# A recommender tower in fp32: the last chunk's sum over d moved to GpSimd, and a ring of three instead of four gram fields

### What does this kernel compute?

```python
def _cin_layer(X0, Xi, W, b):          # W: (128, 39 * Fi), X0: (512, 39, 16)
    Wr = W.reshape(H, F0_, Fi)
    return jnp.einsum('hjk,bjd,bkd->bhd', Wr, X0, Xi) + b[None, :, None]

e = jnp.stack([tbl_f[ids[:, f]] for f in range(39)], axis=1)
Xi, res = e, []
for W, b in ((W0, b0), (W1, b1), (W2, b2)):
    Xi = _cin_layer(e, Xi, W, b)
    res.append(Xi.sum(axis=2))          # sum over the 16 dimensions d
z = jnp.concatenate(res, axis=1)
h = jnp.concatenate([z, dense_ctx], axis=1)
h = jnp.maximum(h @ W_top1 + b_top1, 0.0)
h = jnp.maximum(h @ W_top2 + b_top2, 0.0)
y = h @ W_top3
```

### Which lines change?

The ring goes from four to three slots: `first_split` from 16 to 12, `near` from 23 to 27, `split` from 31 to 35 and `whole` from 8 to 4. The sum over d of the last chunk is taken from VectorE and done by GpSimd in four additions (8, 4, 2 and 1 of 16 dimensions wide), three of them in place on `x1`, placed after the last chunk's first diagonal block.

```diff
-RING = 4
+RING = 3
...
-        z_sums = sem("z_sums")
+        z_sums, z_adds = sem("z_sums"), sem("z_adds")
...
+            def sum_dims_last():
+
+                pool.wait_ge(x1h_ready, CHUNKS)
+                terms, count = x1[:, :].rearrange("p (g d b) -> p g d b", g=GROUPS, d=D), D
+                while count > 2:
+                    count //= 2
+                    pool.tensor_tensor(terms[:, :, 0:count, :], terms[:, :, 0:count, :], terms[:, :, count:2 * count, :],
+                                       ALU.add).then_inc(z_adds, 1)
+                    pool.wait_ge(z_adds, {8: 1, 4: 2, 2: 3}[count])
+                out = z[:, (CHUNKS - 1) * CB:].rearrange("p (g b) -> p g b", g=GROUPS)
+                pool.tensor_tensor(out, terms[:, :, 0, :], terms[:, :, 1, :], ALU.add).then_inc(z_sums, 1)
+
...
+                    if c == CHUNKS - 1 and i == 2:
+                        sum_dims_last()
                     if c == CHUNKS - 1 and i == 3:
                         split_dense()
...
-                                if (g, half) == SUM_DIMS:
+                                if nxt and (g, half) == SUM_DIMS:
                                     sum_dims(c)
```

### What does the profiler show before the change?

How to read it: one execution, slowest core, us unless ns; L and a number is a source line. 1 busy time by engine, 2 the same in 40 slices (tenths; PEclk the granted TensorE clock), 3 DMA queues, 4 the chain that set the end, 5 groups by cost and what they waited for, 6 DMA issues and landing times.

```text
span 652.5 us, 14128 instructions
## 1 busy us (share of the span) xinstructions
PE 619.3 (95%) x2563; PEld 471.9 (72%) x2563; DVE 579.9 (89%) x1230; ACT 548.8 (84%) x1735; POOL 433.0 (66%) x409
## 2 busy tenths in 40 slices
PE   0399999999999999999999999999999999999998
PEld 0157787877787877878787878787777878776573
DVE  0468999999999999999999999999999999999780
ACT  2167989989898989898998989898989889898572
POOL 6779996969696978878686969697885537120000
DMA  7533405041323223150404141322314040000100
GB/s 226 132 98 84 123 12 140 18 129 29 106 53 82 77 54 105 19 140 6 137 17 132 28 115 45 87 71 59 99 26 131 6 134 15 12 2 17 65 0 1
DMA packets 44273, 46.15 MB, mean 71 GB/s; under 512 B 20896, under 2 KB 27264, under 8 KB 44233
## 3 DMA queue, kind: packets, MB, share of 16 engines
q1 hardware_dynamic: 38626, 43.59, 23.6%
q0 software_dynamic: 5120, 1.32, 2.5%
q10 hardware_dynamic: 487, 0.74, 0.4%
HBM read 44.30 MB, written 1.31 MB: 70 GB/s over the span
## 4 chain that ended last, share of the span: by engine, by line
PE 89%; DVE 4%; issue 2%; DMA 2%; POOL 2%; ACTq 0%; DVEq 0%; ACT 0%; SPq 0%
PE ya L509 12%; PE ya L510 12%; PE ya L511 12%; PE yd L509 9%; PE yd L511 8%; PE yd L510 8%; PE acc L485 6%; PE misc L492 5%; PE acc L481 3%; PE acc L480 3%; PE acc L482 2%; DVE chain L632 2%; POOL emb L389 1%; PE yd L583 1%; PE yd L590 1%
## 5 line engine op out<-in xcount | busy, mean ns | idle before, releaser
L758 ACT ACTIVATE prods<-ya,x0t 128x128 f32<-128x128 f32 x1472 | 451.8, 510 | 46.1 <-PE ya L511 45.3
L632 DVE SCALAR_TENSOR_TENSOR chain<-yd,x0t,chain 128x128 f32<-128x128 f32 x768 | 218.1, 342 | 1.8 <-PE yd L511 1.6
L389 POOL DMA_INDIRECT emb<-in_tables,rows x160 | 158.4, 990 | 36.3 <-issue 26.5
L303 POOL TENSOR_TENSOR prod<-tiles,x0a 120x512 f32<-120x512 f32 x105 | 136.8, 1304 | 65.2 <-DMA tiles<-x_rows 61.0
L509 PE MATMUL ya<-w1h,x1h 128*128 128x512 f32 (+1 forms) x384 | 172.4, 449 | 1.1 <-DVE x1l L698 1.1
L510 PE MATMUL ya<-w1l,x1h 128*128 128x512 f32 (+1 forms) x384 | 147.4, 384 | 0.0
L511 PE MATMUL ya<-w1h,x1l 128*128 128x512 f32 (+1 forms) x384 | 147.2, 383 | 0.0
L647 DVE TENSOR_REDUCE x2t<-prods 128x128 f32<-128x1792 f32 x64 | 129.2, 2019 | 2.4 <-DVE chain L632 0.3
L647 DVE TENSOR_REDUCE prods<-prods 128x128 f32<-128x1536 f32 x64 | 111.7, 1745 | 0.0
L509 PE MATMUL yd<-w1h,x1h 128*128 128x512 f32 x256 | 102.1, 399 | 1.9 <-DVE prods L632 1.6
L424 POOL TENSOR_TENSOR prod0l<-prod,prod0h 120x512 fp32r<-120x512 f32 x70 | 91.1, 1302 | 17.7 <-ACT prod0h L767 17.1
(11 more groups left out here) (99 smaller groups left out, 601.2 us busy)
## 6 DMA issues: line engine op xcount, KB each, us to landing
tiles<-x_rows SPq DMA_DIRECT2D x236, 78.0 KB
x0a<-x_rows SPq DMA_DIRECT2D x45, 80.0 KB
emb<-in_tables,rows POOLq DMA_INDIRECT x160
w<-in_w SPq DMA_DIRECT2D x3, 832.0 KB, 10.7
w<-in_w SPq DMA_DIRECT2D x13, 192.0 KB, 2.5
tiles<-x_rows SPq DMA_DIRECT2D x32, 42.0 KB
x<-x_rows SPq DMA_DIRECT2D x16, 78.0 KB
x<-x_rows SPq DMA_DIRECT2D x16, 77.8 KB
```

The lines of the kernel that those rows point to most:

```text
L303: engine.tensor_tensor(prod0[:, i % L0_PRODS, :], tiles[:, slot, :], x0a[:, :], ALU.mult).then_inc(prod0_ready, 1)
L389: pool.indirect_dma_start(emb[:, c % 2, fo * D:(fo + 1) * D], None, a["tables"], bass.IndirectOffsetOnAxis(ap=rows[:, c, fo:fo + 1].bitcas ...
L632: dve.scalar_tensor_tensor(out, product, x, run if step else b1[:, :], ALU.mult, ALU.add).then_inc(yd_used, 1)
L758: mm = act.activation(prods[:, :, slot_of(q) + i], ya[(NA * g + k) % YA][:, i * H:(i + 1) * H], ACT.Copy, scale=turned(c)[:, g * F1 + j:g ...
```

### How long did it take before?

| | |
|---|---|
| median of 3 runs | 654.66 us (653.82 to 654.77) |
| the profiled execution | 654.33 us, span 652.5 us |
| granted TensorE clock, mean | 1.000 |
| TensorE matmul busy | 619.3 us, 95% |
| VectorE busy | 579.9 us, 89% |
| ScalarE busy | 548.8 us, 84% |
| GpSimd busy | 433.0 us, 66% |
| share of the chain of waits: TensorE, VectorE | 89%, 4% |

### What was predicted before the run?

VectorE was taken to bound the last chunk and TensorE the last layer; -1.1 - 0.8 + 0.1 + 0.2 = -1.6 us, from 654.66 to 653.0 us, range 652.2 to 654.1.

### Did it help?

About level: a run takes 0.25% less time than it did.

| | before | after |
|---|---|---|
| median of 13 runs | 654.17 us (653.06 to 656.44) | 652.88 us (651.03 to 654.15) |
| span of the profiled execution | 652.5 us | 650.5 us |
| TensorE, VectorE busy | 619.3, 579.9 us | 619.4, 582.6 us |
| granted TensorE clock, mean | 1.000 | 1.000 |

The ratio of the times is 0.9975 with a 95% interval of 0.9966 to 0.9984: the kernel became faster by a quarter of a percent, 1.6 us (1.0 to 2.2). The medians alone differ by 1.3 us. The two profiled spans differ by 2.0 us, but 0.8 us of that lies ahead of everything that changed: the first VectorE reduction of the last chunk starts at 567.89 us before and at 567.09 us after.

The account below looks back on a forecast made before the run.

Parts of the forecast that it names:

- the ring's part: Last layer: 0.8 us saved by four more split fields, less 0.1 for a late first one and 0.2 for slower pace.
- VectorE sets the pace of the last chunk, so its reduction of 1.19 us is worth 1.1: Last chunk: VectorE works without a gap; rows overlap by about 0.1, so moving the reduction takes 1.1 us off the path.
- GpSimd has room for it: Last chunk: four shrinking additions of about 2 us land in GpSimd's waits of some 7 us for TensorE, delaying nothing.
- Four fields from whole to split save 0.8 us: Last layer, TensorE: whole fields at 0.89 us, split at 0.68; four more split give 4 x 0.21 = 0.8 us less.
- The first split field is 0.1 us late: Last layer: longer rounding and subtraction of the weights, some 0.5 us each, only just fit; 0.1 us allowed.
- The loop through three slots slows the pace to 0.69 us: Last layer: loop of 2.0 us against 2.04 for three fields; with small signalling delay, pace may be 0.69 instead of 0.68.
- the loss of 0.2 us: Last layer: the slower pace of 0.69 us may cost another 0.2 us over 35 fields.
- The feared case: Last layer: three-deep loop takes 2.3 us, 35 fields lose 3 us against 1.9 gained, time 655.8; slower had chance 0.06.
- The milder case: Last layer: ring only eats the split fields' gain, about 653.8 us, within 0.2%; chance of within 0.2% was 0.34.

### Why was the prediction right, and where its terms were off?

**The outcome.** The kernel became faster by 1.6 us (1.0 to 2.2), from 654.17 to 652.88 us by medians, where 1.6 us had been forecast. The main cause is the sum over d of the last chunk, which left VectorE. From the last chunk's first reduction to the first field of the last layer passed 38.70 us before and 37.63 after, and with the sum alone moved (and the ring left at four) 37.62 us and a total 0.9 us (0.3 to 1.6) below before. Shortening the ring adds 0.21 us: the last layer went from 28.21 to 28.00 us, and with the ring alone shortened it took 27.99. Together that is 1.28 us, inside the measured interval and close to the 1.29 us between the medians. So by the traces the forecast gain was 0.3 us too large, nearly all of it in the ring's part, and that it equals the measured 1.6 to the tenth is luck. The forecast time of 653.0 us had luck too: it started from 654.66 us, the median of three runs, 0.5 us above the median of thirteen.

**VectorE sets the pace of the last chunk, so its reduction of 1.19 us is worth 1.1: right.** The part of the step that decided it was that VectorE's rows there follow each other without idle time while TensorE waits for the buffers that VectorE frees: 1.6 us of such waits before, 0.5 after. The measured gain is 1.07 us, less than the row's 1.19, because a row overlaps the next one by some 0.1: the reduction started at 590.20 us and the multiply-add behind it at 591.29. Here the row was worth the 1.09 us from its own start to the next row's start and not its own length.

**GpSimd has room for it: right.** The four additions ran from 566.40 to 568.41 us, 2.0 us as estimated from one subtraction at 1.3 us (of 120x512 elements in the trace, where the forecast said 128x512), and GpSimd's wait for TensorE behind them shrank from 7.43 to 5.47 us. The additions took 0.75, 0.46, 0.32 and 0.25 us while the elements of a partition fell from 256 over 128 and 64 to 32, so in this tree of additions the time did not halve with each level. VectorE's rows beside them kept their length (1.75 us for the reduction in both traces).

**Four fields from whole to split save 0.8 us: mis-sized, it is 0.7.** A whole field is one fp32 product, a split field three fp32r products. The forecast divided the 7.11 us of eight whole fields by eight, 0.89 each. From the first whole field's start to the first split field in the chain pass 7.10 us with eight whole fields and 3.67 with four, so four fields are worth 3.43 and one is worth 0.86; the other 0.24 us is there with either number. Against 0.681 for a split field that is 0.18 us a field, 0.71 for four. The Trainium skill states on its page "FP8 and Floating Point Precision", section "TensorE Precision Notes", that true FP32 takes four passes through the array. The trace nearly agrees: 0.86 us for a whole product of 128x512 against 0.227 for one of the split field's three is a ratio of 3.8. So three products are the cheaper way.

**The first split field is 0.1 us late: it was 0.21.** TensorE now gets to it after four whole fields instead of eight, while VectorE first has a longer subtraction of the weights (3.76 us for 3456 columns instead of 3.22 for 2944) and begins with the gram fields at 608.04 us. Its first low half was ready 0.69 us later, and the third product's weight load waited 0.36 us for it. The field took 0.89 us instead of 0.68. With three slots but eight whole fields it took 0.71, so the late start is gone when VectorE has the time. ScalarE's longer rounding of the weights (3.14 us instead of 2.71) did fit beside the last gram group, as forecast: the stretch before the last layer took 37.63 us with it and 37.62 without.

**The loop through three slots slows the pace to 0.69 us: right, but the loss of 0.2 us was mis-sized, it is 0.3.** The pace was forecast well and its price multiplied wrongly: 0.01 us over 35 fields is 0.35, not 0.2. The gram fields' halves go through the ring's three slots in turn, and a slot can be filled again only when TensorE is done with it. The loop runs from the weight load of a field's third product over ScalarE's rounding (0.65 us later) and VectorE's subtraction (0.67 us later, 0.69 long) to the third product three fields on, which starts at least 0.05 us behind VectorE's end: 2.06 to 2.07 us, against 3 x 0.68 = 2.04 that TensorE needs. The fields behind the first took 0.689 us each. That this is the cause is shown by two runs, one execution of each. With the same three slots and only 31 split fields, so that nothing starts late, the pace was 0.690; with ScalarE let into the high half of a slot one product earlier the pace was 0.681 again, and the last layer took 27.72 us instead of 28.00. VectorE's subtractions were as long there, so it is not their length that sets the pace. Over 34 fields 0.0085 us each makes 0.29 us.

**The ring's sum.** 0.71 - 0.21 - 0.29 = 0.21 us, as the last layer's 28.21 and 28.00 us show, where 0.8 - 0.1 - 0.2 = 0.5 had been forecast. All three terms erred to the same side. The feared case, a loop of 2.3 us that would make the kernel slower, did not come: the loop was 2.07. The milder case, a ring that only eats the gain of the split fields, came much nearer; it had been put at about 653.8 us, though 654.66 less the 1.1 of the sum over d is 653.6.

**What the times alone could not show.** The time at which the last chunk's first reduction started varied from 567.09 to 568.89 us among six traces, with code that is the same in all six up to the last chunk. The differences are there early: the first such reduction of the whole kernel, in the first chunk, already started anywhere from 44.76 to 46.67 us, with 45.56 in the trace before and 44.76 in the one after, the same 0.80 us apart as at the last chunk. VectorE's products of layer 0 ahead of it wait for loads; which of those waits makes the difference is not shown. A part worth 0.2 us is only to be seen between two marks inside a trace.

### What carries over to other kernels?

Find the engine that has no idle time in the stretch that ends last, and move off it what an engine with a wait of several microseconds can do: the gain to expect is the distance from the row's start to the next row's start, here 1.09 us for a row of 1.19, and 1.07 was measured. Before a ring is shortened, add up the way of one slot from its release over each engine back to its use and compare it with slots times the consumer's pace; here a loop 0.03 us longer than the 2.04 us of three fields cost every field a third of that, 0.3 us in all. If it is short, release each half of a slot at its own last reader, which here gave back 0.28 us.

### What did the runs show of the hardware?

- When the consumer was held by the loop, its delay did not show as idle time: TensorE's rows stayed gapless, 0.23 us each, and the view of waits listed nothing for the 34 fields. The loss of some 9 ns a field was visible only in the pace (0.689 instead of 0.681 us a field) and in the 52 to 68 ns between VectorE's end and TensorE's weight load, and only a comparison of two paces brought it out.
- The Trainium skill's page "Perfetto Trace Analysis", section "Tensor Engine Instruction (MATMUL, LD_WEIGHTS)", says that a matmul's end in the profile is an estimate from its size. The rows fit that, though no run here shows the true end: most of a split field's products last 0.39 us in the timeline and start 0.23 apart. The pace was therefore taken from the chain's rows, which do not overlap and each run from one product's recorded end to the next one's, and it comes out the same between the starts of the weight loads (680 ns with four slots, 689 on average with three).
- With four slots the third product's weight loads came 680 ns apart in every field behind the third, to the nanosecond, while the pace through three slots wandered between 678 and 697 ns. With the high half released early it was 680 in every steady field again. In these traces the jitter came and went with the loop that was longer than three fields.
